# Seven-product blocks of a sparse feed-forward layer: sums added in PSUM by VectorE, and the picks spread over the pairs

### What does this kernel compute?

```python
x = layernorm(x + attn(x))         # gate, Taylor terms, silu FFN with F = 1248
inter = x @ c1_w.T @ c2_w.T        # rank 16, 1792 columns
idx = argmax of each block of 32 columns of inter    # 56 picks per token
h = relu(einsum("bkm,bm->bk", w1[idx], x))
x = layernorm(x + einsum("bk,bkm->bm", h, w2t[idx]))
```

### What was edited?

The sums of the quadrants stay in `pa` and `pb`: VectorE adds the copies into PSUM in place, and the masking multiplication reads PSUM and writes `work`. P5 is added by VectorE as well, and GpSimd's `add_products` is gone. The slots in the banks are exchanged (P1 is in the upper half of `pa`), and pair 0 begins with P2. ScalarE's activations wait for both halves of the mask. The picks of tiles 11 to 15 go two to a pair, in ten pairs, with the cut of `z` in one pair more per tile; the product of `z`, the x1 parts and the DMA queue's order follow. One sum job of the weights moves into the first phase, and the sum blocks of the weights lie in trios, with the fourth block in place of a weight block.

```diff
-SLOT_S2, SLOT_S4, SLOT_S3, SLOT_S1 = range(4)
+SLOT_S3, SLOT_S2, SLOT_S4, SLOT_S1 = range(4)
 SLOT_T1, SLOT_T3, SLOT_T4, SLOT_T2 = range(4)
 SPREAD_HALVES = ((0, 8), (8, C2))
-SUM_JOBS = (("w", 0), ("w", 1), ("x", 0, 0), ("x", 0, 1), ("w", 2), ("w", 3), ("w", 4), ("w", 5), ("w", 6),
+SUM_JOBS = (("w", 0), ("w", 1), ("w", 2), ("x", 0, 0), ("x", 0, 1), ("w", 3), ("w", 4), ("w", 5), ("w", 6),
             ("x", 1, 0), ("x", 1, 1), ("x", 2, 0), ("x", 2, 1), ("x", 3, 0), ("x", 3, 1))
-
-JOB_IN_SWIGLU = {11: 0, 12: 1, 17: 2, 18: 3, 19: 4}
-JOB_IN_SPARSE = {0: 5, 1: 6, 2: 7, 3: 8, 4: 9, 5: 10, 8: 11, 9: 12, 15: 13, 16: 14}
+JOB_IN_SWIGLU = {9: 0, 12: 1, 14: 2, 17: 3, 18: 4, 19: 5}
+JOB_IN_SPARSE = {0: 6, 2: 7, 3: 8, 4: 9, 5: 10, 10: 11, 12: 12, 17: 13, 19: 14}
+Z_AT = {0: 11, 4: 12, 7: 13, 11: 14, 14: 15}
+PICKS_AT = {2: (11, 0), 3: (11, 2), 5: (12, 0), 6: (12, 2), 9: (13, 0), 10: (13, 2), 12: (14, 0), 13: (14, 2), 16: (15, 0), 17: (15, 2)}
+X1_AT = {2: 12, 4: 13, 6: 14, 10: 15}
 
 
...
+        kept_at = W1_AT + 2 * W1_SLOT + 2 * QUAD
+        p5_kept, p1_kept, p1_and_p7 = words(kept_at, HT), words(kept_at + HT, HT), words(kept_at + HT, 2 * HT)
+        p57_kept = words(kept_at, 4 * HT).rearrange("p (a b t) -> p a b t", a=2, b=2)[:, :, 0, :]
+        q_kept = words(W1_AT + 8 * W1_SLOT + 2 * QUAD + TRIO, HT)
...
                 if n:
-                    pe.wait_ge(c11_ready, n)
-                block_product(pa[:, low_half], w_block(0, 0), x_block(0, 0), True).then_inc(p1_ready, 1)
+                    pe.wait_ge(pa_masked, n)
+                else:
+                    block_product(pa[:, lower], w_block(0, 1), x_block(1, 0), True)
+                block_product(pa[:, upper], w_block(0, 0), x_block(0, 0), n > 0).then_inc(p1_ready, 1)
                 if n:
-                    pe.wait_ge(c12_ready, n)
+                    pe.wait_ge(pb_masked, n)
                 else:
                     pe.wait_ge(swiglu_ready, N1)
                 if u == 0:
                     pe.wait_ge(sums_lo, SUM_JOBS.index(("x", g, 1)) + 1)
                 if g == 0:
                     pe.wait_ge(sums_lo, SUM_JOBS.index(("w", u)) + 1)
-                block_product(pb[:, low_half], w_sum(SLOT_S1), x_sum(SLOT_T1), True)
-                block_product(pb[:, high_half], w_sum(SLOT_S3), x_sum(SLOT_T3)).then_inc(p57_ready, 1)
-                if between is not None:
+                block_product(pb[:, lower], w_sum(SLOT_S1), x_sum(SLOT_T1), True)
+                block_product(pb[:, upper], w_sum(SLOT_S3), x_sum(SLOT_T3)).then_inc(p57_ready, 1)
+                if between is not None and n:
                     between(KC // 2)
                 pe.wait_ge(p1_taken, n + 1)
-                block_product(pa[:, high_half], w_block(0, 1), x_block(1, 0))
-                block_product(pa[:, low_half], w_sum(SLOT_S2), x_sum(SLOT_T2)).then_inc(p26_ready, 1)
+                if n:
+                    block_product(pa[:, lower], w_block(0, 1), x_block(1, 0))
+                block_product(pa[:, upper], w_sum(SLOT_S2), x_sum(SLOT_T2)).then_inc(p26_ready, 1)
                 if between is not None:
+                    if not n:
+                        between(KC // 2)
                     between(KC - 1)
-                if after_first is not None:
-                    after_first()
                 pe.wait_ge(p57_taken, n + 1)
-                block_product(pb[:, low_half], w_sum(SLOT_S4), x_block(1, 1))
-                block_product(pb[:, high_half], w_block(1, 1), x_sum(SLOT_T4)).then_inc(p34_ready, 1)
-
-            def unit2(g, u, after_first, after_hidden, after_third, kind, start=False, between=None):
-
-                seven_products(g, u, between, after_first)
-                after_hidden()
+                block_product(pb[:, lower], w_sum(SLOT_S4), x_block(1, 1))
+                block_product(pb[:, upper], w_block(1, 1), x_sum(SLOT_T4)).then_inc(p34_ready, 1)
+
...
+            def unit2(g, u, kind):
+
+                n = g * U2 + u
+                tile = Z_AT.get(n)
+                seven_products(g, u, z_product(tile, tile // TPG, tile % TPG, pick_a) if n in Z_AT else None)
+
+                def after_first():
+                    if n in PICKS_AT:
+                        tile, k = PICKS_AT[n]
+                        scores(tile, k, pick_a)
+                        scores(tile, k + 1, pick_b)
+
                 if kind == "phase 1":
                     before = GROUPS * U1 - 1
                     for j in range(2):
                         pe.wait_ge(act_lo, before * 2 + j + 1)
                         second_product(before, j, lambda part: w1_part(1 - j, 2, part), False, j == 1,
                                        done=down_ready if j else None)
-                        if j == 0:
-                            after_third()
-                    return
-                if kind != "none":
-                    second2(g, u, kind, after_third)
+                elif kind != "none":
+                    second2(g, u, kind, after_first)
 
...
                 act.wait_ge(p1_ready, n + 1)
                 if n:
-                    act.wait_ge(c11_ready, n)
-                act.activation(p1_kept, pa[:, 0:HT], ACT.Copy).then_inc(p1_taken, 1)
+                    act.wait_ge(pa_masked, n)
+                act.activation(p1_kept, pa[:, HT:GT], ACT.Copy).then_inc(p1_taken, 1)
                 act.wait_ge(p57_ready, n + 1)
-                if n:
-                    act.wait_ge(c22_ready, n)
-                act.activation(p57_kept, pb[:, :], ACT.Copy).then_inc(p57_taken, 1)
+                act.activation(p57_kept, pb[:, :].rearrange("p (a t) -> p a t", a=2), ACT.Copy).then_inc(p57_taken, 1)
                 act.wait_ge(p26_ready, n + 1)
                 if n:
-                    act.wait_ge(c12_ready, n)
-                act.activation(q_kept, pa[:, 0:HT], ACT.Copy).then_inc(q_taken, 1)
-
-            def hidden(g, u, high=None, late=False, early=None):
-                take_products(g * U2 + u)
-                if early is not None:
-                    x1_high(early + (GROUPS - 1) * TPG)
+                    act.wait_ge(pb_masked, n)
+                act.activation(q_kept, pa[:, HT:GT], ACT.Copy).then_inc(q_taken, 1)
+
+            def hidden(g, u):
+                unit = g * U2 + u
+                take_products(unit)
+                if unit in X1_AT:
+                    x1_high(X1_AT[unit])
+                act.wait_ge(pa_masked, unit + 1)
+                act.wait_ge(pb_masked, unit + 1)
                 for j in range(2):
-                    n = g * C2 + u * 2 + j
-                    act.wait_ge(masked, n + 1)
+                    n = unit * 2 + j
                     act.wait_ge(act_lo, N1 + n - 1)
-                    act.activation(late_part(u, j, 0) if late else act_part(GROUPS * U1 + g * U2 + u, j, 0), act32[j], ACT.Relu,
+                    late = g == GROUPS - 1 and u >= LATE
+                    act.activation(late_part(u, j, 0) if late else act_part(GROUPS * U1 + unit, j, 0), act32[j], ACT.Relu,
                                    scale=HID_SCALE)
                     act.activation(act32[j], act32[j], ACT.Relu, scale=HID_SCALE).then_inc(act_hi, 1)
-                if high is not None:
-                    x1_high(high + (GROUPS - 1) * TPG)
-                if g * U2 + u in JOB_IN_SPARSE:
-                    sums_high(JOB_IN_SPARSE[g * U2 + u])
-
...
-            def add_products(n):
-
-                pool.wait_ge(p57_taken, n + 1)
-                if n:
-                    pool.wait_ge(c22_ready, n)
-                step(nc.gpsimd.tensor_tensor(p57_sum, p57_kept[:, 0:HT], p57_kept[:, HT:2 * HT], ALU.add))
-                settle()
-                pool.wait_ge(q_taken, n + 1)
-                pool.wait_ge(act_lo, N1 + 2 * n)
-                nc.gpsimd.tensor_tensor(act32[1][:, HT:GT], p57_sum, q_kept, ALU.add).then_inc(c22_ready, 1)
...
+            def outer(a):
+
+                return a.rearrange("p (q t) -> p q t", q=4)[:, 0:4:3, :]
+
+            def halves(a):
+
+                return a.rearrange("p (a t) -> p a t", a=2)
+
             def mask_hidden(g, u):
 
                 n = g * U2 + u
+                dve.wait_ge(p57_taken, n + 1)
                 dve.wait_ge(q_taken, n + 1)
+                step(v.tensor_tensor(pa[:, :], pa[:, :], p1_and_p7, ALU.add))
+                settle()
+                step(v.tensor_tensor(pa[:, HT:GT], pa[:, HT:GT], p5_kept, ALU.add))
                 dve.wait_ge(act_lo, N1 + 2 * n)
-                v.tensor_tensor(act32[0][:, 0:HT], pa[:, HT:GT], p1_kept, ALU.add).then_inc(c11_ready, 1)
-                dve.wait_ge(p34_ready, n + 1)
-                v.tensor_tensor(work32[:, HT:3 * HT].rearrange("p (a t) -> p a t", a=2), pb[:, :].rearrange("p (a t) -> p a t", a=2),
-                                q_kept.unsqueeze(1).broadcast_to([P, 2, HT]), ALU.add).then_inc(c12_ready, 1)
                 if u == 0:
                     dve.wait_ge(spread_in[g][0], 16 * BPC)
```

(248 more changed lines are left out.)

1 line of the change is left out of this document (removed).

### Where does the old version spend its time?

One profiled execution on the slowest core, in us unless ns is written; L12 is line 12 of the kernel. 1 busy time (PEld: TensorE's weight loads), 2 busy tenths in 40 slices (PEclk: granted clock), 3 DMA queues, 4 the chain that ended last, 5 costly groups with the idle time before them and its releaser, 6 DMA issues.

```text
span 755.5 us, 10392 instructions
## 1 busy us (share of the span) xinstructions
PE 719.6 (95%) x3961; PEld 386.8 (51%) x3961; DVE 552.0 (73%) x986; ACT 263.8 (35%) x440; POOL 313.8 (42%) x292
## 2 busy tenths in 40 slices
PE   8999999999999999999999896989989997999995
PEld 3444444444444444444444454556556664666763
DVE  6888987887878777977879897874867575227237
ACT  1575456427421112211222233243233333333340
POOL 0453523111111115511145697994943385334350
PEclk9999999999999999999999998999979998999998
DMA  9545339010010000010002110031023000230101
GB/s 333 223 171 149 56 68 366 12 56 0 2 30 19 18 6 18 19 26 12 15 18 47 47 47 15 18 61 43 1 75 75 1 23 23 56 98 20 38 1 56
DMA packets 40833, 44.67 MB, mean 59 GB/s; under 512 B 25296, under 2 KB 33104, under 8 KB 39888
## 3 DMA queue, kind: packets, MB, share of 16 engines
q1 hardware_dynamic: 37808, 39.29, 16.7%
q0 software_dynamic: 2112, 4.19, 3.2%
q10 hardware_dynamic: 864, 0.53, 0.2%
HBM read 34.33 MB, written 4.42 MB: 51 GB/s over the span
## 4 chain that ended last, share of the span: by engine, by line
PE 58%; DVE 24%; issue 4%; ACT 2%; DMA 1%; POOL 1%; SPq 0%; DVEq 0%; ACTq 0%
PE acc L520 19%; PE pb L500 11%; PE pa L500 10%; PE pb L754 7%; PE pa L754 6%; DVE big L1696 4%; DVE big L1694 2%; DVE big L1692 2%; PE acc L597 2%; DVE work L1832 2%; DVE big L1698 2%; PE acc L866 1%; DVE big L1661 1%; DVE small L1592 1%; DVE work L1576 1%
## 5 line engine op out<-in xcount | busy, mean ns | idle before, releaser
L520 PE MATMUL acc<-big,work 128*128 128x512 f16 x1038 | 234.4, 379 | 0.0
L1125 POOL TENSOR_TENSOR work<-work 128x512 f16<-128x512 f32 x92 | 109.2, 1198 | 292.9 <-ACT work L1010 229.3
L520 PEld LDWEIGHTS acc<-big,work 128*128 128x128 f16 x1038 | 101.6, 98 | 115.9 <-issue 0.2
L500 PE MATMUL pa<-xs,big 128*128 128x512 f16 x480 | 111.3, 379 | 0.0
L500 PE MATMUL pb<-xs,big 128*128 128x512 f16 x480 | 110.1, 379 | 0.0
L597 PE MATMUL acc<-big 128*128 128x512 f16 x336 | 73.9, 379 | 0.3 <-DVE big L1439 0.2
L500 PEld LDWEIGHTS pa<-xs,big 128*128 128x128 f16 x480 | 46.1, 98 | 54.1
L500 PEld LDWEIGHTS pb<-xs,big 128*128 128x128 f16 x480 | 46.1, 98 | 53.3
L1010 ACT ACTIVATE work<-work 128x512 f16<-128x512 f32 x40 | 25.2, 630 | 130.7 <-DVE work L1576 130.7
L1096 ACT ACTIVATE work<-work 128x512 f16<-128x512 f32 x52 | 32.4, 624 | 103.0 <-DVE work L1832 103.0
L1819 DVE TENSOR_TENSOR work<-pa,big 128x256 f32<-128x256 f32 x28 | 11.7, 419 | 75.9 <-ACT big L1086 67.0
(11 more groups left out here) (210 smaller groups left out, 1013.7 us busy)
## 6 DMA issues: line engine op xcount, KB each, us to landing
big<-in_w_all SPq DMA_DIRECT2D x2, 3840.0 KB, 17.4
big<-in_x_t SPq DMA_DIRECT2D x16, 256.0 KB, 7.8
rows<-in_x POOLq DMA_DIRECT2D x4, 1024.0 KB, 11.6
big<-spread_rows SPq DMA_DIRECT2D x16, 256.0 KB, 6.3
big<-in_w_all SPq DMA_DIRECT2D x2, 1536.0 KB, 11.4
big<-spread_rows SPq DMA_DIRECT2D x16, 192.0 KB, 4.7
out<-rows SPq DMA_DIRECT2D x3, 1024.0 KB, 5.9
big<-in_w_all SPq DMA_DIRECT2D x1, 2048.0 KB, 14.6
```

What stands on the lines that cost most here:

```text
L500: mm = nc.tensor.matmul(dst[:, :], weights(wp)(kc * P, P), x_part16(g, xp, kc), start=(kc == 0 and wp == xp), stop=(kc == KC - 1 and wp == 1))
L520: mm = nc.tensor.matmul(acc[t][:, :], act_part(pair, j, ap, t * P, P), weights(wp)(0, H), start=(first and ap == wp), stop=(last and ap == 1))
L1125: nc.gpsimd.tensor_tensor(act_part(pair, j, 1), act32[j], act_part(pair, j, 0), ALU.subtract).then_inc(act_lo, 1)
```

### How fast was the old version?

| what | us |
|---|---|
| time, median of 3 runs | 755.88 (753.89 to 757.71) |
| the profiled execution's own time | 757.25 |
| its span | 755.5 |
| TensorE busy in the span | 719.6 (95%) |
| VectorE busy | 552.0 (73%) |
| ScalarE busy | 263.8 (35%) |
| GpSimd busy | 313.8 (42%) |

### What happened to the run time?

The kernel takes 727.67 us (median; 726.74 to 728.12), the one before 755.35 us in the same comparison.

The account below looks back on a forecast made before the run. TensorE was taken to bound the second phase. Late masks net 6.5 us, spread picks about 1.5, 1.4 and perhaps 1, the clock 3: about 13 us less, 743 us, 8 in 10 between 733 and 753.

Parts of the forecast that it names:

- the next mask starts 12.4 us after the moments' first instruction: Pair 15, second phase: a 2.3 us pick stands ahead of the four-row normalisation; TensorE then waits up to 3.5 us.
- the next mask about 4 us earlier: At the normalisation: taking the pick and VectorE's wait for GpSimd's sum off its front starts the next mask about 4 us earlier.
- 2.5 us new before pair 23: Last token group: a new stall of 2.5 us before pair 23, which had no pick and no stall.
- about 3 us saved of each of three late masks: Masks after the normalisation: about 3 us less in each of three; 6.5 us net of the new stall.
- ScalarE's lateness: Pair 1: spread picks save about 1.5 us of it.
- turned scores: Spread picks save 1.4 us of waits for turned scores.
- transposes: The x1 transposes: spread picks save perhaps 1 us of them.
- one pick of 2.3 us: Pair 15: a pick of 2.3 us ahead of the normalisation, which the change takes off its front.
- the mask is longer and its slack hides it: Ordinary pairs: the mask grows some 1 us per pair but ends within its slack of some 5 us.
- The clock: Granted clock, falling to 0.66 after the waits: no longer falling gives 0 to 9 us, taken as 3.

### Why was the prediction right in direction and wrong in size?

- **Main cause.** The kernel is 27.7 us faster (755.35 to 727.67) because in the second phase TensorE waits less for the masks and for ScalarE's copy of P1, and its clock falls less behind such waits. The largest single cause is the place of GpSimd's sum jobs: they ran beside the normalisation of four rows, which VectorE does between two masks, and stretched it. Moving four of them away brings the old kernel from 755.23 to 745.14 us, and moving them back costs the new one 10.6 us. The new schedule as a whole, with the old mask, takes 732.64 us, 22.7 of the 27.7; the new mask gives the other 5.0. By difference, the schedule gives some 12 us beside the four jobs. About 8 of them are gained ahead of pair 8: its mask starts at 521.10 us with the new schedule and the old mask, and at 529.20 with only the four jobs moved. Which of the moves there does it stays open.
- **The step that failed: "the next mask starts 12.4 us after the moments' first instruction", taken as the normalisation's own length.** Only 7.2 to 7.4 us are its own. The rest was VectorE's four-column instructions, 0.16 us each when alone, at 0.57 to 1.45 us beside GpSimd's. The trace of before showed both: 12.43 us in pair 15, with a sum job, and 7.15 us in pair 22, without. The prediction read pair 22 only as a pair without a stall, not as a pair with a shorter normalisation. The diff showed the moved jobs, and the prediction gave them no price; their price is 10 us. It had the next mask about 4 us earlier; from the mask of pair 15 to the next it is now 10.67 us instead of 19.32, 8.65 less.
- **Consequence: "2.5 us new before pair 23", and about 3 us saved of each of three late masks.** With the copy of P1 behind them the three cost TensorE 4.0 to 5.6 us each. The new stall didn't come, and two of the three are gone entirely. The masks of pairs 9 and 16 start at 526.47 and 596.74 us, early enough for TensorE's next pair. TensorE waits for one mask only, that of pair 2, where GpSimd still has a sum job and the normalisation takes 10.83 us: 0.6 us for `pb` and then 2.1 us for the P1 copy. The last group has no stall either: its stretch is 7.64 us, and the forecast had the longer mask late there behind the same 12 us.
- **The first group was under-valued.** The forecast had 3 us of its late mask, 1.5 of ScalarE's lateness, 1.4 of turned scores and 1 of transposes, 6.9 us. Between 420 and 520 us of the span TensorE's idle time falls by 9.6 us, from 12.4 to 2.8, and with the clock the kernel is 14.3 us ahead by the mask of pair 8. Two of the waits that went had no term: 2.88 us for a P1 copy behind the mask of pair 4, and 1.76 us in the first pair for VectorE's last step of the first phase.
- **Right: a pick ahead of the normalisation costs.** With two picks put there in three groups the kernel takes 737.17 us, 9.5 more. The forecast had one pick of 2.3 us leave. What that one pick, the new places of `z` and the x1 parts, and the sum job moved into the first phase bring of the 22.7 us, beside the 10 of the four jobs, wasn't measured one by one.
- **Right: the mask is longer and its slack hides it.** It is five instructions for four, 3.4 us from first to last, and the ordinary pairs keep TensorE at 15.00 us of 15. Under-valued: the mask counted as a cost, and is, with GpSimd's adds gone and the products reordered, a gain of 5.0 us (732.64 to 727.67), all of it in the first group. Its multiplication reads PSUM and takes 746 to 749 ns always, where the old one took 743 to 1717; TensorE's waits for the P1 copy fall from 8.1 to 3.4 us with it. That the one brings the other is read from the traces and not shown alone.
- **The clock was mis-sized.** It was taken as 3 us of a possible 9. TensorE's busy time fell by 11.3 us on the same matmuls, and the mean granted clock rose from 0.978 to 0.995: stretches at 0.66 and 0.77 behind the stalls are at 1.00. The idle time fell by 18.0 where about 10 were forecast. This follows in part from the failed step: the forecast kept a part of every stall, and so of the slow clock behind it, and nearly all of them went.
- **GpSimd's mere activity beside the normalisation costs time, but less than the sum jobs.** Ten unused adds there cost 3.1 us against the same adds in pairs without one (730.27 and 727.15 us), and stretch the normalisation from 7.3 to 9.8 us. They give about 30% of what the sum jobs cost; that these give more by their longer instructions and by ScalarE's copy is read from traces and not shown alone.

The Trainium skill, "SBUF — State Buffer", section "SBUF: two separate sides", calls the port pair that VectorE and GpSimd share "an **exclusive lock**, not a bandwidth split": a VectorE instruction in a two-port mode shares it with GpSimd's, and so does one with two inputs in SBUF if GpSimd's reads SBUF; whichever starts first has it for the whole instruction, and the other waits. The traces here agree: with four sum jobs put back, an instruction of 0.17 us took 2.05 us beside one of GpSimd of 2.14 us, and ended with it. Its section "Who interferes with whom" says that with at most one input in SBUF, outside those modes, there is no contention. The mask's 746 to 749 ns with the other operand in PSUM fit that, and so do the moments' instructions, with one input, which take 675 to 695 ns each in the second phase, with GpSimd at work or not.

### What carries over to other kernels?

Before pricing a chain of tiny VectorE instructions, compare its durations in several places of the trace; if they differ, look at what GpSimd runs beside each. Work of GpSimd with a free choice of place belongs beside VectorE's instructions that read PSUM, whose length didn't change here, not beside a chain of small dependent ones. One input alone is no safe sign: the four that scale the rows have one, and took 2.80 us beside a sum job and 1.91 without. A stall is paid twice, in its own time and in the lower clock behind it (18.0 and 11.3 us here), so count both when one is removed entirely.

### What did the runs show of the hardware that was not expected?

- A four-column instruction of 0.16 us took up to 2.05 us; it ends with GpSimd's instruction. The delay goes by the length of GpSimd's instruction, 0.58 us beside 256 columns, 1.07 beside 512 and 2.05 beside 1024, not by VectorE's work.
- In a row of dependent small instructions beside GpSimd's back-to-back adds on 256 columns, every second one took 0.58 us and the others 0.16.
- Moving an operand to PSUM costs the multiplication nothing (747 ns against a median of 751) and takes away its spread (1717 ns at most).
